# A decoder layer on eight cores: three PSUM copies on ScalarE, interleaved tokens, 72-column maxima products, and new orders on four engines

## The chip, the cores and the metric

The kernel runs on all 8 cores of one Trainium2 chip. Each core computes its own 128 tokens, without talking to the others. The metric is the device time in microseconds (us) of the slowest core. The engines of a core are TensorE (PE; its weight loads are shown as PEld), VectorE (DVE), ScalarE (ACT), GpSimd (POOL) and SyncE (SP), which here only issues transfers. Each engine runs its own instructions in the order of the program, and engines wait for each other by semaphores.

## The reference

One decoder layer with x of shape (4, 256, 256) and a context of shape (4, 256, 128); three residual steps, each followed by a layer norm. The cut below leaves out reshapes.

```python
# 1: differential attention, 16 heads, two maps per head, D = 8, causal
q = (x @ Wq.T) * D ** -0.5;  k = x @ Wk.T;  v = x @ Wv.T
attn = softmax(q @ k.T + causal)                 # 32 maps
out = (attn[:, 0] - lam * attn[:, 1]) @ v       # lam from exp(sum(lq * lk))
out = out * rsqrt(mean(out * out) + 1e-5) * g * (1 - LAMBDA_INIT)
x = layernorm(x + out @ Wo.T)
# 2: cross attention of the context with itself, applied to x over tokens' features
energy = (ctx @ xWq.T + bq) @ (ctx @ xWk.T + bk).T
x = layernorm(x + x @ softmax(energy).T)
# 3: feed-forward
x = layernorm(x + (silu(x @ Wg.T) * (x @ Wu.T)) @ Wd.T)
```

## The kernel before

**Tokens and cores.** Two cores share one sequence of 256 tokens. Core h owns the tokens of parity h, 64 in each half of the sequence. The keys and values are made for all 256 tokens on both cores. In `x_tr` (x transposed, features on partitions) each block of 128 tokens holds the 64 own tokens first and then the 64 others. The own tokens' columns are thus `x_tr[:, a, e, 0:HALF]`, and `own_gathered` copies them together into `x_own`.

**Stages on TensorE.** Nine warm-up matmuls; the projections of keys, queries, values and of the context; transposes of the stacked keys and queries (L598, L609), since every fp32 number is split into three bf16 parts that are stacked in the contraction. `scores(pair)` (L624, L626) makes the scores of two heads with the queries on partitions; VectorE takes their maxima from PSUM (L922, with the causal mask added). GpSimd splits the maxima into parts (`split_maxima`), and `maxima_transposed(quad)` (L640, L641) turns them with a product whose stationary operand has 12 columns (3 parts by 4 heads). ScalarE copies the result to `mT` (`maxima_out`). `scores_transposed(head)` (L656, L657, L662) makes the scores once more with the keys on partitions, and L662 subtracts the maxima and masks in the same accumulation. ScalarE takes the exponential (`prob_exp`, L445). `times_v(quad)` (L672) multiplies with v with 32-column stationary operands, `pv_transposed` (L680) turns the outcome, and `combine` on VectorE with `inverse_norms` on GpSimd (L347) makes the normalised heads.

**Cross attention.** `project_context`, `context_out` (ScalarE), `energy` (L583), `cross_maxima` (VectorE, L940), `cross_exp` (ScalarE, L404), `cross_inverse` (VectorE, L945), `cross_scaled` (GpSimd, L326 and L327, which sets `a_ready`), `cross_transposed` (TensorE, L687), `cross_out` (ScalarE). The mean-free map `mix` multiplies the own tokens (`residual_mixed`) and the output weights (`weights_mixed`).

**Feed-forward.** `gates`, `ups` and `down` on TensorE, with a tanh on ScalarE and products on VectorE. The first layer norm's deviation is only found while the gates run, and it is spread over partitions by `deviation_spread`.

**Copies out of PSUM.** `keys_out(quad)` brings a transposed key block to `k_tr`, `queries_out` a query block to `q_tr`, in two halves of 64 partitions (m = 0 and 1). Before, ScalarE makes keys 0 to 2 and the m = 1 query halves; VectorE makes keys 3 and the m = 0 halves of all three groups.

**Order.** Nothing is scheduled by a program: each engine's order is the list of calls at the end of its block. Every engine takes its instructions in that order, and a wait holds up all that stands behind it. The loads are all issued at the start, two on ScalarE's queue and the others on SyncE's.

Of the kernel before, what the change touches and what calls it, by code (L numbers as in the profile page):

```python
# [29 lines left out]
F32 = mybir.dt.float32  # L30
# [5 lines left out]
P = 128  # L36
# [3 lines left out]
HALF = OWN // 2  # L40
# [16 lines left out]
M_ROWS = PARTS * 4  # L57
V_COLS = 32
# [13 lines left out]
def decoder_layer(nc, xT, x, ctxT, wqT, wkT, wvT, woT, woN, small_in, xwT, wgT, wuT, wdT, unseen_in, pick_in, out):  # L72
    with ExitStack() as ctx:
# [7 lines left out]
        x_tr = sb("x_tr", [P, TB, EB, P])  # L81
# [30 lines left out]
        maxima = sb("maxima", [P, QUADS, 2, PARTS, 4])  # L112
# [21 lines left out]
        x_own = sb("x_own", [P, EB, OWN])  # L134
# [29 lines left out]
        a_centred, x_gathered = sem("a_centred"), sem("x_gathered")  # L164
# [26 lines left out]
        seen_zeros, later_made, later_zeros = sem("seen_zeros"), sem("later_made"), sem("later_zeros")  # L191
        lambda_ready, gated_ready, tilted_ready = sem("lambda_ready"), sem("gated_ready"), sem("tilted_ready")
# [23 lines left out]
        def blk(i):  # L216
            return slice(P * i, P * i + P)

# [55 lines left out]
        def _(pool):  # L274
# [13 lines left out]
            link(nc.gpsimd.memset(v_sb[:], 0.0))  # L288
            nc.gpsimd.memset(v_sb[:, :, :, DV:DV + 1], 1.0).then_inc(v_ones, 1)
# [39 lines left out]
            def own_gathered():  # L329
                pool.wait_ge(loaded["x_tr"], 16)  # L330
                own = x_tr[:].rearrange("p a e t -> p e a t")[:, :, :, 0:HALF]
                nc.gpsimd.tensor_copy(x_own[:].rearrange("p e (a t) -> p e a t", a=TB), own).then_inc(x_gathered, 1)

# [26 lines left out]
            nc.gpsimd.memset(mT[:], 0.0).then_inc(later_zeros, 1)  # L360
            stack_queries(1)
# [3 lines left out]
            gains_scaled()  # L365
            weights_scaled(0)
            split_maxima(0)
            later_masks()
            own_gathered()
            weights_scaled(1)  # L370
# [4 lines left out]
            split_maxima(3)  # L375
            inverse_norms(0)
            inverse_norms(1)
# [6 lines left out]
        def _(act):  # L384
# [22 lines left out]
            def queries_out(group):  # L407

                act.wait_ge(qT_ready, group + 1)
                heads, rows = QUERY_HEADS[group], slice(STACK, 2 * STACK)  # L410
                nc.scalar.activation(q_tr[rows, heads, :, 1].bitcast(F32), qT_banks[group][rows].rearrange("p (u a i) -> p u a i", a=TB, i=HALF // 2),
                                     ACT.Copy).then_inc(qT_out[group], 1)
# [82 lines left out]
            queries_out(0)  # L495
            keys_out(0)
            keys_out(1)
            context_out()
            keys_out(2)
            queries_out(1)  # L500
            cross_exp()
            queries_out(2)
            values_out()
            maxima_out(0)
            prob_exp(0)
# [9 lines left out]
            prob_exp(7)  # L515
            prob_exp(8)
            prob_exp(9)
            pv_copy(1)
            maxima_out(3)
            prob_exp(10)  # L520
            prob_exp(11)
            prob_exp(12)
            lambda_exp()
# [4 lines left out]
            pv_copy(3)  # L528
            heads_out(0)
            mixed_copy(0)  # L530
            mixed_copy(1)
            mixed_out_to_sbuf()
# [7 lines left out]
        def _(pe):  # L540
# [5 lines left out]
            def project_queries(half):  # L546

                pe.wait_ge(loaded[f"wq{half}"], 16)
                for e in range(EB):
                    for a in range(TB):  # L550
                        mm = nc.tensor.matmul(q_banks[half][HALF * a:HALF * a + HALF, 0:P], x_tr[:, a, e, 0:HALF],
                                              wq_sb[:, half, e], start=(e == 0), stop=(e == EB - 1), skip_group_check=True)
                mm.then_inc(q_proj, 1)

            def project_keys(half):
                pe.wait_ge(loaded["x_tr"], 16)
                pe.wait_ge(loaded[f"wk{half}"], 16)
                for tb in range(TB):
                    mm = matmuls(k_banks[half][:, blk(tb)],
                                 [(x_tr[:, tb, e], wk_sb[:, half, e]) for e in range(EB)])  # L560
                mm.then_inc(k_proj, 1)

            def project_v(i, e):
# [4 lines left out]
                mm = nc.tensor.matmul(v_bank[:, E * i:E * i + E], x_tr[:, i, e], wv_sb[:, e], start=(e == 0), stop=(e == EB - 1))  # L568
# [651 lines left out]
```

## Time and profile before

| | |
|---|---|
| runs | 54.62 and 55.63 us, median 55.12 |
| profiled execution | 54.68 us, span of its slowest core (core 7) 52.8 us |
| spans of the eight cores | 52.0 (core 1) to 52.8 us (cores 5 and 7) |
| TensorE | busy 45.7 us, 87% of the span, 381 instructions |
| VectorE | busy 32.5 us, 62%, 141 instructions |
| ScalarE | busy 22.8 us, 43%, 56 instructions |
| GpSimd | busy 18.9 us, 36%, 46 instructions |
| chain that ended last, by engine | PE 57%, POOL 18%, DMA 9%, DVE 6%, issue 3% |

Busy time counts an instruction from its start to its end. TensorE's matmuls are pipelined and their ends are modelled, so its speed is read from the distance between starts, not from durations. Idle time is shown with what ended it ("<-"). The chain that ended last is followed back from the last instruction, at each step to what released it. The span leaves out what lies around the first and the last instruction, here 54.68 - 52.8 = 1.9 us.

### The profile page before, as it was taken

Reading aid. Unit: us, or ns where it says so; the run is one execution under the profiler, and the core shown is the slowest. Engines: PE = TensorE matmul, PEld = TensorE weight load, DVE = VectorE, ACT = ScalarE, POOL = GpSimd, SP = SyncE. Lnnn points to the kernel's source line nnn. Section 1 sums busy time; section 2 is a strip of 40 time slices with the busy share of each in tenths; the row PEclk is TensorE's granted clock in tenths of the full one; section 3 lists DMA queues with packets and bytes.
Section 4 is the critical chain, followed back from the end, with each engine's and each line's share of the span. In section 5 each row is a group of like instructions: output and inputs, shape, how many; then the busy total and the mean of one; then the engine's idle time right before and its main releaser. Section 6 shows DMA issues by size and latency. Waiting matters only on the chain.

```text
span 52.8 us, 1140 instructions; the slowest of 8 cores (52.0 to 52.8 us)
## 1 busy us (share of the span) xinstructions
PE 45.7 (87%) x381; PEld 33.9 (64%) x381; DVE 32.5 (62%) x141; ACT 22.8 (43%) x56; POOL 18.9 (36%) x46
## 2 busy tenths in 40 slices
PE   4996889998999949999999999999999999996000
PEld 2330769787885736665586757668999999883000
DVE  2860089999999995984339877610852999303230
ACT  0730057748439637999399821463102440000000
POOL 4950001989989970303000298440042000000500
PEclk9999999999999999999999999999999999999999
DMA  0499499998999986000000000000000000000002
GB/s 0 47 253 182 142 285 212 312 348 313 317 366 335 329 310 254 37 0 0 0 0 12 0 6 0 0 0 0 0 0 0 12 0 0 0 0 0 0 7 99
DMA packets 2598, 5.52 MB, mean 104 GB/s; under 512 B 544, under 2 KB 1696, under 8 KB 2208
## 3 DMA queue, kind: packets, MB, share of 16 engines
q1 hardware_dynamic: 2304, 5.18, 32.8%
q10 hardware_dynamic: 288, 0.26, 1.8%
q8 instruction: 3, 0.05, 0.3%
q14 instruction: 3, 0.02, 0.1%
HBM read 5.31 MB, written 0.13 MB: 103 GB/s over the span
## 4 chain that ended last, share of the span: by engine, by line
PE 57%; POOL 18%; DMA 9%; DVE 6%; issue 3%; POOLq 1%
PE s_bank L700 11%; DMA wk_sb<-wkT 9%; PE t_bank L743 8%; PE s_bank L672 6%; PE t_bank L543 5%; PE s_bank L743 5%; PE t_bank L662 5%; PE t_bank L656 4%; POOL k_tm L293 4%; PE t_bank L700 4%; POOL q_tm L302 3%; PE s_bank L680 2%; POOL wo_sb L341 2%; POOL q_tm L301 2%; POOL e_sb L326 2%
## 5 line engine op out<-in xcount | busy, mean ns | idle before, releaser
L922 DVE CUSTOM_DVE_ANT_0 masked<-s_bank,seen_late 128x128 bf16<-128x128 f32 (+1 forms) x32 | 9.4, 347 | 0.8 <-PE s_bank L626 0.8
L445 ACT ACTIVATE prob<-t_bank 128x384 f32<-128x384 f32 x16 | 7.0, 482 | 1.4 <-PE t_bank L662 1.4
L347 POOL TENSOR_TENSOR rms<-ss,half_power 128x4 f32<-128x4 f32 x4 | 4.0, 1016 | 6.1 <-DVE ss L982 5.9
L662 PE MATMUL t_bank<-mT,pick_sb 128*128 128x384 bf16 x16 | 5.2, 326 | 0.0
L779 PE MATMUL s_bank<-const-bfloat16-1.0 128*128 128x512 bf16 x9 | 4.0, 629 | 0.8 <-PEq L1213 0.8
L656 PE MATMUL t_bank<-q_tr,k_tr 128*128 128x256 bf16 x16 | 4.4, 277 | 0.0
L700 PE MATMUL s_bank<-wd_sb,hT 128*128 128x256 f32 x16 | 3.6, 379 | 0.0
L356 POOL TENSOR_TENSOR var<-mv,eps 128x1 f32<-128x1 f32 x1 | 0.2, 189 | 9.3 <-DVE mv L1055 9.3
L657 PE MATMUL t_bank<-q_tr,k_tr 128*128 128x128 bf16 x16 | 3.5, 219 | 0.0
L626 PE MATMUL s_bank<-k_tr,q_tr 128*128 128x256 bf16 x16 | 3.5, 272 | 0.0
L672 PE MATMUL s_bank<-prob,v_sb 128*32 128x256 f32 (+1 forms) x64 | 3.4, 332 | 0.0
L226 POOL TENSOR_TENSOR maxima<-maxima 128x8 f32<-128x8 f32 x8 | 1.6, 199 | 4.6 <-DVE maxima L922 4.3
L700 PEld LDWEIGHTS s_bank<-wd_sb,hT 128*128 128x128 f32 x16 | 3.0, 190 | 0.4
L624 PE MATMUL s_bank<-k_tr,q_tr 128*128 128x128 bf16 x16 | 3.1, 219 | 0.0
L543 PEld LDWEIGHTS t_bank<-wk_sb,x_tr 128*128 128x128 f32 x16 | 1.9, 191 | 1.8 <-DMA x_tr<-xT 1.7
L543 PE MATMUL t_bank<-wk_sb,x_tr 128*128 128x128 f32 x16 | 2.3, 286 | 0.8 <-DMA wk_sb<-wkT 0.8
L300 POOL COPY q_tm<-q_f 128x192 bf16<-128x192 bf16 (+1 forms) x2 | 0.8, 425 | 5.8 <-DVE q_tm L899 5.6
L779 PEld LDWEIGHTS s_bank<-const-bfloat16-1.0 128*128 128x128 bf16 x9 | 1.2, 140 | 2.7 <-issue 2.7
L743 PE MATMUL t_bank<-u_tr,wu_sb 128*128 128x128 f32 x24 | 2.8, 275 | 0.0
L871 DVE TENSOR_SCALAR k_f<-t_bank 128x256 f32<-128x256 f32 x2 | 0.8, 420 | 3.2 <-PE t_bank L543 3.2
L394 ACT ACTIVATE k_tm<-k_f 128x384 bf16<-128x384 bf16 x2 | 1.0, 514 | 4.0 <-DVE k_f L871 4.0
L743 PEld LDWEIGHTS t_bank<-u_tr,wu_sb 128*128 128x128 f32 x24 | 2.8, 192 | 0.0
(144 smaller groups left out, 113.0 us busy)
## 6 DMA issues: line engine op xcount, KB each, us to landing
wg_sb<-wgT SPq DMA_DIRECT2D x1, 1024.0 KB, 10.4
wu_sb<-wuT SPq DMA_DIRECT2D x1, 1024.0 KB, 12.7
wd_sb<-wdT SPq DMA_DIRECT2D x1, 1024.0 KB, 14.7
x_tr<-xT SPq DMA_DIRECT2D x1, 256.0 KB, 4.5
wv_sb<-wvT SPq DMA_DIRECT2D x1, 256.0 KB, 6.6
wo_sb<-woT SPq DMA_DIRECT2D x1, 256.0 KB, 7.8
wo_by_out<-woN SPq DMA_DIRECT2D x1, 256.0 KB, 8.0
wk_sb<-wkT ACTq DMA_DIRECT2D x1, 128.0 KB, 4.7
```

The costliest lines, as they stand in the source:

```text
L347: nc.gpsimd.tensor_tensor(rms[:, quad], ss[:, quad], half_power[:], ALU.pow).then_inc(rms_ready, 1)
L445: nc.scalar.activation(prob[:, unit].rearrange("p m c -> p (m c)"), st_banks[unit][:, 0:2 * MAP], ACT.Exp, scale=SCALING).then_inc(exp_don ...
L543: mm = nc.tensor.matmul(out_ap, lhsT, rhs, start=(n == 0), stop=(n == len(pairs) - 1))
L626: mm = nc.tensor.matmul(bank[:, P:3 * P], q_tr[:, head, 1].rearrange("p m i -> p (m i)"), k_tr[:, head].rearrange("p b k -> p (b k)"), sta ...
L656: nc.tensor.matmul(to[:, :, 0:TB], k_tr[:, head, 0], q_tr[:, head].rearrange("p a m i -> p m a i"), start=True, stop=False, skip_group_che ...
L657: nc.tensor.matmul(to[:, :, TB], k_tr[:, head, 1], q_tr[:, head, 1], start=False, stop=False, skip_group_check=True)
L662: nc.tensor.matmul(bank, pick_sb[:, head % 4], mT[:, head // 4 % 2].rearrange("p m c -> p (m c)"), start=False, stop=True, skip_group_chec ...
L672: mm = nc.tensor.matmul(to[:, :, queries], v_sb[:, kb, 4 * quad + j], prob[:, 4 * quad + j, :, cols], start=(kb == 0), stop=(kb == 1), ski ...
L700: return nc.tensor.matmul(out_ap, lhsT, rhs, start=start, stop=stop, skip_group_check=True)
L743: mm = nc.tensor.matmul(bank, w[:, e, blk(tile)], u_tr[:, e], start=(e == 0), stop=(e == EB - 1))
L779: nc.tensor.matmul(warm_bank, nc.const_aps.tensor(1.0, [P, P], BF16), nc.const_aps.tensor(1.0, [P, 512], BF16), start=True, stop=True)
L922: ins = nc.vector.tensor_tensor_reduce(masked[:, j, cols], s_bank[:, j, cols], mask, 1.0, LOWEST, ALU.add, ALU.max, maxima[:, pair // 2, l ...
```

## The change and its diff

1. **Copies.** `keys_out(3)` and the m = 0 halves of query groups 1 and 2 move from VectorE to ScalarE. `queries_out` on ScalarE takes m as an argument. VectorE keeps `queries_out(0, 0)`.
2. **Tokens.** In each block own tokens and the others alternate, and `x_tr` is laid out feature block first. `own_tokens(e)` takes every second column, 128 of them. The query projection is then two matmuls of 128 stationary columns for each half of the features, in place of four of 64; `residual_mixed` reads `x_tr` directly, and `own_gathered` is gone. The masks follow the new key order.
3. **Maxima.** The stationary operand of `maxima_transposed` has 72 columns in place of 12; the 60 more are zeros, written once by GpSimd. ScalarE still copies 12 rows.
4. **Orders.** All four engines' lists change.

```diff
+M_COLS = 72
-        maxima = sb("maxima", [P, QUADS, 2, PARTS, 4])
+        maxima = sb("maxima", [P, QUADS, 2, M_COLS // 4, 4])
+        def own_tokens(e):
+            return x_tr[:, e].rearrange("p a t -> p (a t)")[:, 0::2]
+            nc.gpsimd.memset(maxima[:, :, :, PARTS:], 0.0).then_inc(rows_zeroed, 1)
...
-                for e in range(EB):
-                    for a in range(TB):
-                        mm = nc.tensor.matmul(q_banks[half][HALF * a:HALF * a + HALF, 0:P], x_tr[:, a, e, 0:HALF],
-                                              wq_sb[:, half, e], start=(e == 0), stop=(e == EB - 1), skip_group_check=True)
+                mm = matmuls(q_banks[half][:, 0:P], [(own_tokens(e), wq_sb[:, half, e]) for e in range(EB)])
...
-                to = mT_bank[0:M_ROWS, 0:2 * MAP].rearrange("p (m a i) -> p m a i", m=2, a=3)
+                to = mT_bank[0:M_COLS, 0:2 * MAP].rearrange("p (m a i) -> p m a i", m=2, a=3)
...
-                add(u_bank[:, 0:E], x_own[:, n], mix[:, n], start=(n == 0))
+                add(u_bank[:, 0:E], own_tokens(n), mix[:, n], start=(n == 0))
```

The orders, at the places that matter for what follows. A further one: on TensorE `project_context` now stands ahead of `scores(0)` and `energy` ahead of `scores(1)`; before, both stood one call or more behind.

GpSimd, from the last key part (L293, L299) to the first two `cross_scaled` instructions. Before:

```order
L293 COPY k_tm<-k_r 128x16x3x8
L336 TENSOR_SCALAR g_scaled<-small 128x2 [waits in_small]
L341 TENSOR_SCALAR wo_sb<-wo_sb,small 128x256 [waits in_small,in_wo]
L226 TENSOR_TENSOR maxima<-maxima 128x2x4 [waits s_max]
L226 TENSOR_TENSOR maxima<-maxima 128x2x4 [waits m_step]
L308 COPY mT<-seen_late 128x4x2x64 [waits later_zeros,in_unseen]
L332 COPY x_own<-x_tr 128x256 [waits in_x_tr]
L341 TENSOR_SCALAR wo_sb<-wo_sb,small 128x256 [waits in_small,in_wo]
L326 TENSOR_SCALAR e_sb<-e_sb,erec 128x256 [waits e_exp,e_inverse]
L327 TENSOR_TENSOR e_sb<-e_sb,ident 128x128 [waits pool_step]
```

Of the change:

```order
L299 COPY k_tm<-k_r 128x16x3x8
L231 TENSOR_TENSOR maxima<-maxima 128x2x4 [waits s_max]
L231 TENSOR_TENSOR maxima<-maxima 128x2x4 [waits m_step]
L332 TENSOR_SCALAR e_sb<-e_sb,erec 128x256 [waits e_exp,e_inverse]
L333 TENSOR_TENSOR e_sb<-e_sb,ident 128x128 [waits pool_step]
```

The mask copy to `mT` went to the start of the program, the weights' scaling behind the last maxima split, the gains' behind the first `inverse_norms`, and the gathering is gone.

ScalarE, from the key block copies to the first exponential of the attention (L445). L398 is `keys_out`, L411 `queries_out`, L419 `context_out`, L404 `cross_exp`, L424 `values_out`, L440 `maxima_out`. Before:

```order
L411 ACTIVATE q_tr<-s_bank 64x8x32 [waits qT_ready]
L398 ACTIVATE k_tr<-s_bank 128x512 [waits kT_ready] x2
L419 ACTIVATE qkx<-t_bank,small 128x256 [waits in_small,x_proj]
L419 ACTIVATE qkx<-t_bank,small 128x256
L398 ACTIVATE k_tr<-t_bank 128x512 [waits kT_ready]
L411 ACTIVATE q_tr<-t_bank 64x8x32 [waits qT_ready]
L404 ACTIVATE e_sb,esum<-t_bank,neg_emax 128x256 [waits e_max]
L404 ACTIVATE e_sb,esum<-t_bank,neg_emax 128x256
L411 ACTIVATE q_tr<-t_bank 64x16x32 [waits qT_ready]
L424 ACTIVATE v_sb<-t_bank 128x32x16 [waits v_ones,v_proj]
L440 ACTIVATE mT<-t_bank 12x384 [waits later_made,mT_ready]
L445 ACTIVATE prob<-t_bank 128x384 [waits st_ready]
```

Of the change:

```order
L419 ACTIVATE qkx<-t_bank,small 128x256 [waits in_small,x_proj]
L419 ACTIVATE qkx<-t_bank,small 128x256
L398 ACTIVATE k_tr<-s_bank 128x512 [waits kT_ready]
L411 ACTIVATE q_tr<-t_bank 64x8x32 [waits qT_ready] x2
L398 ACTIVATE k_tr<-t_bank 128x512 [waits kT_ready]
L404 ACTIVATE e_sb,esum<-t_bank,neg_emax 128x256 [waits e_max]
L404 ACTIVATE e_sb,esum<-t_bank,neg_emax 128x256
L411 ACTIVATE q_tr<-t_bank 64x16x32 [waits qT_ready] x2
L424 ACTIVATE v_sb<-t_bank 128x32x16 [waits v_ones,v_proj]
L440 ACTIVATE mT<-t_bank 12x384 [waits later_made,mT_ready]
L398 ACTIVATE k_tr<-t_bank 128x512 [waits kT_ready]
L445 ACTIVATE prob<-t_bank 128x384 [waits st_ready]
```

Two query copies and the last key copy have come in, the context's pair stands ahead of the second key block, and ahead of it only one key and one query copy remain.

ScalarE, around the copy of the second `times_v` (L459). Before:

```order
L440 ACTIVATE mT<-t_bank 12x384 [waits st_ready,mT_ready]
L445 ACTIVATE prob<-t_bank 128x384 [waits st_ready] x4
L459 ACTIVATE pv_sb<-s_bank 128x256 [waits pv_ready]
L440 ACTIVATE mT<-t_bank 12x384 [waits st_ready,mT_ready]
L445 ACTIVATE prob<-t_bank 128x384 [waits st_ready] x3
```

Of the change:

```order
L440 ACTIVATE mT<-t_bank 12x384 [waits st_ready,mT_ready]
L445 ACTIVATE prob<-t_bank 128x384 [waits st_ready] x2
L459 ACTIVATE pv_sb<-s_bank 128x256 [waits pv_ready]
L445 ACTIVATE prob<-t_bank 128x384 [waits st_ready] x2
L440 ACTIVATE mT<-t_bank 12x384 [waits st_ready,mT_ready]
```

The copy moved ahead of two exponentials. On TensorE the first two `times_v` stand together now, ahead of the ninth head's transposed scores; before, the ninth and the tenth head stood ahead of the first and the second. VectorE's list takes the row maximum behind the first pair of maxima and the reciprocal behind the second; before, behind the second and the third.

## Rows read from the trace of the kernel before

**Rows 1.** the chain that ended last, core 7: start us, us, engine, output, line

```profile
8.86 0.34 POOL q_tm L300
...
19.06 0.66 PE t_bank L687 x4
...
35.12 0.31 PE s_bank L712
...
48.27 0.45 DVE stats L1054
```

**Rows 2.** the same chain of core 1

```profile
18.25 0.66 PE t_bank L687 x4
...
47.46 0.44 DVE stats L1054
```

**Rows 3.** timeline, GpSimd and TensorE, 15 to 19 us: start us, us, instruction, [idle before]

```profile
15.18 0.48 POOL L226 TENSOR_TENSOR maxima<-maxima 128x8 f32<-128x8 f32 x2
...
15.60 0.61 POOL L308 COPY mT<-seen_late 128x512 bf16<-128x512 bf16 x1
...
16.54 0.48 POOL L341 TENSOR_SCALAR wo_sb<-wo_sb,small 128x256 f32<-128x256 f32 x1
...
16.99 0.48 POOL L326 TENSOR_SCALAR e_sb<-e_sb,erec 128x256 f32<-128x256 f32 x1
...
19.06 0.66 PE L687 MATMUL t_bank<-ident,e_sb 128*128 128x128 f32 x4 [0.72 <-POOL e_sb L327]
```

**Rows 4.** timeline, the energy chain over TensorE, ScalarE and VectorE

```profile
10.83 1.03 PE L577 MATMUL t_bank<-ctx_tr,xw_sb 128*128 128x256 f32 x4
...
11.90 0.47 ACT L419 ACTIVATE qkx<-t_bank,small 128x256 f32<-128x256 f32 x1 [0.88 <-PE t_bank L577]
...
14.46 0.68 DVE L940 TENSOR_REDUCE neg_emax<-t_bank 128x2 f32<-128x512 f32 x1
...
15.17 0.47 ACT L404 ACTIVATE e_sb<-t_bank,neg_emax 128x256 f32<-128x256 f32 x1 [1.50 <-DVE neg_emax L940]
...
16.23 0.17 DVE L945 RECIPROCAL erec<-esum 128x2 f32<-128x2 f32 x1
```

**Rows 5.** timeline, issue of the context's load

```profile
3.04 0.43 SPq L252 DMA_DIRECT2D ctx_tr<-ctxT  x1
```

**Rows 6.** DMA issues: transfer, queue, size, median us from issue to landing

```profile
ctx_tr<-ctxT SPq DMA_DIRECT2D x1, 128.0 KB, 5.3
```

**Rows 7.** groups of instructions by shape: busy us, mean ns

```profile
L910 DVE COPY q_tr<-t_bank 64x512 f32<-64x512 f32 x1 | 0.7, 661 | 0.0
...
L398 ACT ACTIVATE k_tr<-t_bank 128x512 f32<-128x512 f32 x1 | 0.6, 598 | 0.0
...
L910 DVE COPY q_tr<-t_bank 64x256 f32<-64x256 f32 x1 | 0.4, 410 | 0.0
```

**Rows 8.** page, costliest groups: busy us, mean ns, idle before

```profile
L922 DVE CUSTOM_DVE_ANT_0 masked<-s_bank,seen_late 128x128 bf16<-128x128 f32 (+1 forms) x32 | 9.4, 347 | 0.8 <-PE s_bank L626 0.8
```

**Rows 9.** timeline, TensorE around a full and around a 12-column product

```profile
21.20 0.27 PE L626 MATMUL s_bank<-k_tr,q_tr 128*128 128x256 bf16 x1
21.32 0.28 PE L656 MATMUL t_bank<-q_tr,k_tr 128*128 128x256 bf16 x1
...
22.61 0.27 PE L626 MATMUL s_bank<-k_tr,q_tr 128*128 128x256 bf16 x1
22.81 0.22 PE L640 MATMUL t_bank<-ident_bf,maxima 128*12 128x128 bf16 x1
22.87 0.27 PE L641 MATMUL t_bank<-ident_bf,maxima 128*12 128x256 bf16 x1
23.08 0.28 PE L656 MATMUL t_bank<-q_tr,k_tr 128*128 128x256 bf16 x1
```

**Rows 10.** timeline, ScalarE's second exponential and its last two

```profile
20.77 0.49 ACT L445 ACTIVATE prob<-t_bank 128x384 f32<-128x384 f32 x1 [0.18 <-PE t_bank L662]
...
29.50 0.87 ACT L445 ACTIVATE prob<-t_bank 128x384 f32<-128x384 f32 x2
```

More of the change, by code:

```diff
@@ L360, in _ @@
             nc.gpsimd.memset(mT[:], 0.0).then_inc(later_zeros, 1)
+            later_masks()
             stack_queries(1)
@@ L375, in _ @@
             split_maxima(3)
+            weights_scaled(0)
+            weights_scaled(1)
             inverse_norms(0)
+            gains_scaled()
             inverse_norms(1)
@@ L494, in _ @@
             first_keys(1)
-            queries_out(0)
             keys_out(0)
+            queries_out(0, 1)
+            context_out()
             keys_out(1)
-            context_out()
+            queries_out(1, 1)
+            queries_out(1, 0)
             keys_out(2)
-            queries_out(1)
             cross_exp()
-            queries_out(2)
+            queries_out(2, 1)
+            queries_out(2, 0)
             values_out()
             maxima_out(0)
+            keys_out(3)
             prob_exp(0)
@@ L528, in _ @@
             pv_copy(3)
+            mixed_copy(0)
             heads_out(0)
-            mixed_copy(0)
+            mixed_out_to_sbuf()
             mixed_copy(1)
-            mixed_out_to_sbuf()
             heads_out(1)
@@ L559, in project_keys @@
                     mm = matmuls(k_banks[half][:, blk(tb)],
-                                 [(x_tr[:, tb, e], wk_sb[:, half, e]) for e in range(EB)])
+                                 [(x_tr[:, e, tb], wk_sb[:, half, e]) for e in range(EB)])
                 mm.then_inc(k_proj, 1)
@@ L817, in _ @@
             scores_transposed(7)
+            times_v(0)
+            times_v(1)
             scores_transposed(8)
-            times_v(0)
             scores_transposed(9)
-            times_v(1)
             maxima_transposed(3)
@@ L825, in _ @@
             scores_transposed(11)
+            pv_transposed(1)
             scores_transposed(12)
-            pv_transposed(1)
             scores_transposed(13)
@@ L831, in _ @@
             scores_transposed(15)
+            pv_transposed(2)
             residual_mixed(0)
-            pv_transposed(2)
             times_v(3)
@@ L846, in _ @@
             gates(0)
+            gates(2)
             gates(1)
-            gates(2)
             deviation_spread()
@@ L1113, in _ @@
             combine(1, 3)
+            combine(2, 0)
             combine(1, 4)
-            combine(2, 0)
             combine(2, 1)
```

92 lines of the change are left out of this document (38 added, 54 removed).

## The prediction

> **What bounds the kernel now.** I read the chain of waits first. From 19.06 us on it is TensorE almost without a break, to the statistics at 48.27 [rows 1]; before 19.06 it runs over GpSimd. On core 1 the same two events stand at 18.25 and 47.46 [rows 2]: 29.2 us apart on both cores, although the first is 0.8 us earlier. So everything behind the four transposes of `cross_transposed` (L687) is rigid, and their start decides when a core ends. The timeline shows what they wait for: TensorE idles 0.72 us for GpSimd's `e_sb`, and GpSimd did four things ahead of `e_sb` that nobody needs then (`later_masks` and `own_gathered`, 0.94 together from 15.60 to 16.54, and `weights_scaled`, 0.48 each time; the small `gains_scaled` stands there too) [rows 3]. So there are two ways to gain: start L687 earlier, or shorten what follows.
>
> **The start of L687.** It needs `a_ready` from GpSimd, and TensorE must have got there. Three chains meet.
>
> GpSimd: its scaling starts at 16.99 and ends at the start of L687, 2.07 us later [rows 3]. It needs `e_inverse`, ready 0.17 behind 16.23 [rows 4]. In the new order the removed steps no longer stand between; then the energy chain decides. That chain before: context projection 10.83, `context_out` 11.90, row maximum 14.46, `cross_exp` 15.17, reciprocal 16.23 [rows 4]. Now the projection is issued ahead of the first scores. Its inputs are there: issued at 3.04, landed 5.3 later, at 8.3 [rows 5, 6]. TensorE's query transposes wait for the same event as GpSimd's 8.86 [rows 1] and then pass four tiles, so the projection can start near 9.2, 1.6 earlier than 10.83; ScalarE first makes one key copy (0.60 [rows 7]) and one query copy, so I place `context_out` at 10.3, also 1.6 earlier. The row maximum then is bound by VectorE: it moves ahead of the second pair of maxima (9.4 us for 8 pairs, 1.17 a pair [rows 8]), of a query copy of 0.41 [rows 7] that leaves VectorE, and of one key part, which I take as long as that copy. 14.46 - 1.17 - 0.41 - 0.41 = 12.5, say 12.7. ScalarE has to fit `keys_out(2)` in ahead of the exponentials; its key block comes out of TensorE near 12.7, so the exponentials start at 13.35 instead of 15.17. They take 1.06 to the reciprocal [rows 4]: it is done near 14.6. GpSimd still stacks queries and keys until about 14.5 and splits the first maxima (0.48 [rows 3]), to 15.0. 15.0 + 2.07 gives 17.0 for `a_ready`, 2.0 earlier.
>
> VectorE: the two query copies (0.66 and 0.41) and the last key copy (about 0.6, by ScalarE's row [rows 7]) leave it, some 1.7 us ahead of the fourth pair. The reciprocal can stall it a little at 14.5, since it now stands behind the second pair. Pairs at 14.6 + 0.41 for the key part, then 1.17 for the third and 1.17 for the fourth, give the fourth pair done near 17.3.
>
> ScalarE takes those three copies: 0.60 plus two query copies, which I price at no more than VectorE's 0.41 and 0.66, 1.6 together. 14.4 (exponentials) + 1.2 for two copies + 0.6 for the values + 0.47 for the first maxima product gives 16.8. This frees TensorE for the first transposed scores, which end at 17.2. So L687 starts at 17.2: **-1.86 us**. Three engines arrive within 0.5 us of each other, so no single error of 0.3 us upsets this.
>
> Other edits ahead of this point cost nothing: the query projections with 128 columns in place of two times 64 are half as many matmuls, and the key block behind them is wanted by VectorE only near 9.0; the zeroing of 60 columns of `maxima` and `later_masks` lie where GpSimd has nothing to do until 8.86 [rows 1].
>
> **The stretch behind it.** On TensorE a step into or out of a product with few columns costs time. A 256-column matmul is followed after 0.12 by another full one, but after 0.20 by the 12-column product; and that one's 256 columns take 0.21 until the next full matmul [rows 9]: about 0.09 each way. Behind L687 I count 12 such steps before (three maxima products, four `times_v`, the third product touching the second `times_v`) and 6 now: the maxima products have 72 columns, and the first two `times_v` stand together. 6 x 0.09 is 0.55 us less TensorE work. That 72 columns count as full no row shows. Its bounds: no gain at all (then only the two joined steps save, 0.2), or all of it; I take all, as the row nearest in kind (the 128-column one) says. The Trainium skill, in TensorEngine Tiling (Array Packing), Key Properties, says that a change of tiling mode drains the engine, with column tiles of 32, 64 and 128; the 0.09 agrees. The same skill, TensorE: Matmul & The Clock Gate, LDWEIGHTS (loading the stationary operand), has load time grow with columns, 60 more columns then being 50 ns each; eight loads would be an estimated 0.4 us lost, and the time 53.6. The rows show such loads lying under the matmul ahead, so I leave it out.
>
> This saving is not paid out, as ScalarE paces here. From its second exponential (20.77) to the end of its last (29.50 + 0.87) it takes 9.60 us [rows 10], with the same instructions in both orders. Ahead of the first exponential it now has `keys_out(3)` (0.60), but L687 finishes 17.65, and `cross_out` and this exponential follow as before; I place the second exponential at 18.75 (-2.0). In the new order the copy of the second `times_v` stands ahead of the ninth exponential, and that `times_v` needs the eighth: ScalarE idles about 1.1 there, against about 0.75 before. So the last exponential ends at 28.7, -1.65. The path on (last `times_v`, `pv_transposed`, the combine, GpSimd's power, the head transposes at 35.12 [rows 1]) holds the same work; I place that transpose at 33.5, -1.6. `mixed_copy(1)` now stands behind `mixed_out_to_sbuf` on ScalarE and delays the last head copy by about 0.1. The FFN's new orders (gates 0, 2, 1, 3; both tilts first; the residual sum earlier) move nothing: TensorE has 32 matmuls of gates and as many of ups to hide them.
>
> **The sum.** -1.86 (L687) - 0.55 (fewer steps) + 0.8 (ScalarE's pace takes that back and 0.25 more) + 0.1 (the copy order) = -1.5. The profiled execution took 54.68 with a span of 52.8. 54.68 - 1.5 = **53.2 us**, 3.5% below the median of 55.12 and 2.7% below the profiled run. The median is of two runs, 54.62 and 55.63, and I take the lower as the normal one.
>
> **Rivals.**
> *ScalarE or VectorE gives half of it back.* Each now has an in-order wait on the other: VectorE's reciprocal waits for the exponentials, which stand behind `keys_out(2)`. If the exponentials come 0.9 later than I say (the cores' inputs land at different times), the pairs of maxima and all behind them come 0.9 later: 53.2 + 0.9 = 54.1. For it speaks that three engines meet within 0.5; against, that core 1 and core 7 differ by only 0.8 in all.
> *TensorE gets its saving too.* If ScalarE idles no more than before, 0.25 comes back and half of the 0.55: 52.7.
> *Nothing changes.* If L687 starts early but the second exponential does not, as keys, queries and values all queue on ScalarE, the 1.6 us of copies cancel the 1.5: 54.8. For it: ScalarE's 9.60 us [rows 10] are nearly filled; against: the copies fall where it waits, ahead of `cross_exp` and of L687.
> *Slower.* `project_context` stands ahead of the first scores on TensorE, whose order is fixed. With inputs at 8.3 there is 0.9 us of slack. Each us of landing past 9.2 costs a us of everything: landing at 12.0 would cost 2.8, less 1.5, and give 56.0. It decides from 10.7 on; rows 5 and 6 speak against it.
>
> **Numbers.** Forecast with its neighbours (52.6 to 53.8) 0.50; TensorE's saving 0.10; half given back 0.20; nothing 0.13; slower 0.07. Two per cent is about what a measurement can tell from no change, here 54.0. The forecast, the faster case and a third of the second are under it: 0.67 faster; 0.26 within; 0.07 slower. The range 52.4 to 54.4 leaves out a part of "nothing", the slower case and a little at the low end.
>
> **What would show it.** L687 at 17.0 to 17.5 with no wait for `e_sb`; the row maximum near 12.7, the reciprocal near 14.6; the fourth pair done near 17.3; the matmul behind a 72-column product starting 0.11 after its 256 columns (0.2 would refute that term); the second exponential near 18.8, the last ended near 28.7; the distance from L687 to the final statistics 29.4 to 29.6 against 29.2. I am wrong if that distance grows past 30, or if L687 starts after 18.

## The result, and the profile after

| | before | changed |
|---|---|---|
| median of all runs | 55.35 us (10) | 54.12 us (11) |
| ratio of times | 1 | 0.966 (95% interval 0.961 to 0.971) |
| profiled execution, time / slowest span | 54.68 / 52.8 us | 53.6 / 51.6 us |
| TensorE / VectorE / ScalarE busy | 45.7 / 32.5 / 22.8 us | 44.7 / 31.8 / 23.7 us |

The change makes the kernel 3.4% faster, 1.9 us by the ratio. The medians stand only 2.2% apart because in six of the changed kernel's runs one or two cores ended 1 to 6 us behind the others, at a granted clock of 0.84 in one of them (58.47 us) and of 0.98 to 0.99 in the other five (54.12 to 54.68 us), and the ratio leaves such runs of both kernels out. The forecast was 53.2 us; the other runs of the changed kernel lie between 52.70 and 53.27.

The chain that ended last, on core 7 of the kernel before, begins with the first key clamp (start us, us, engine, output, line):

```profile
6.63 0.44 DVE k_f L871
```

The same chain in the changed kernel, core 7. It answers to [rows 1]:

```profile
0.72 4.33 DMA wk_sb<-wkT
...
17.38 0.64 PE t_bank L688 x4
...
30.09 0.33 PE s_bank L712
...
33.21 0.11 PE s_bank L712
...
46.22 0.44 DVE stats L1049
```

GpSimd is gone from its part ahead of the transposes. The cross transposes (now L688) start 1.7 us earlier than on core 7 before, the second head transpose (33.21) 1.9 earlier than 35.12, the final statistics 2.05 earlier than 48.27. But core 7 is not the core that sets the time. On core 0, the slowest, the chain begins elsewhere:

```profile
1.63 6.38 DMA wq_sb<-wqT
...
8.05 1.63 PE t_bank L546 x12
...
18.33 0.64 PE t_bank L688 x4
...
47.17 0.44 DVE stats L1049
```

Its second query weights landed at 8.0, and the transposes start at 18.33: 0.95 later than on core 7. What follows is rigid again: 28.84 us on both cores by these rows, where it was 29.2 [rows 1, 2].

The energy chain and GpSimd on core 7, timeline (start us, us, instruction, idle before). It answers to [rows 3, 4]:

```profile
9.30 1.08 PE L577 MATMUL t_bank<-ctx_tr,xw_sb 128*128 128x256 f32 x4
...
10.42 0.84 ACT L419 ACTIVATE qkx<-t_bank,small 128x256 f32<-128x256 f32 x2 [0.41 <-PE t_bank L577]
...
12.48 0.69 DVE L935 TENSOR_REDUCE neg_emax<-t_bank 128x2 f32<-128x512 f32 x1
...
13.42 0.47 ACT L404 ACTIVATE e_sb<-t_bank,neg_emax 128x256 f32<-128x256 f32 x1
...
14.47 0.17 DVE L940 RECIPROCAL erec<-esum 128x2 f32<-128x2 f32 x1
14.54 0.75 POOL L231 TENSOR_TENSOR maxima<-maxima 128x8 f32<-128x8 f32 x2 [0.42 <-DVE maxima L917]
15.28 0.48 POOL L332 TENSOR_SCALAR e_sb<-e_sb,erec 128x256 f32<-128x256 f32 x1
...
17.35 0.42 PEld L688 LDWEIGHTS t_bank<-ident,e_sb 128*128 128x128 f32 x4 [0.25 <-POOL e_sb L333]
```

Each event stands within 0.3 us of the place that the prediction gave it. Between the reciprocal and the scaling only the maxima split is left. One event that the prediction named came later than that: the fourth pair of maxima was done at 17.66, not near 17.3. The fifth scores stand behind the transposes on TensorE, so this held up nothing here.

TensorE around a maxima product, core 7, answering to [rows 9]:

```profile
20.80 0.27 PE L626 MATMUL s_bank<-k_tr,q_tr 128*128 128x256 bf16 x1
20.91 0.22 PE L641 MATMUL t_bank<-ident_bf,maxima 128*72 128x128 bf16 x1
20.97 0.27 PE L642 MATMUL t_bank<-ident_bf,maxima 128*72 128x256 bf16 x1
21.08 0.27 PE L657 MATMUL t_bank<-q_tr,k_tr 128*128 128x256 bf16 x1
```

The product with 72 columns starts 0.11 behind the full one, and the next full one 0.11 behind its 256 columns; with 12 columns these were 0.20 and 0.21.

ScalarE from its second exponential to its last, core 7, answering to [rows 10]:

```profile
18.77 0.49 ACT L445 ACTIVATE prob<-t_bank 128x384 f32<-128x384 f32 x1
...
23.48 0.38 ACT L459 ACTIVATE pv_sb<-s_bank 128x256 f32<-128x256 f32 x1 [0.98 <-PE s_bank L673]
...
26.94 0.38 ACT L459 ACTIVATE pv_sb<-s_bank 128x256 f32<-128x256 f32 x1 [0.27 <-PE s_bank L673]
27.34 0.87 ACT L445 ACTIVATE prob<-t_bank 128x384 f32<-128x384 f32 x2
```

From 18.77 to 28.21 these are 9.44 us, where the prediction had 9.9 to 10. And the second exponential stands 18.77 - 17.35 = 1.42 behind the transposes, where it was 20.77 - 19.06 = 1.71.

### The profile page after: what moved, and what is told of

Its sections match the earlier page's. It is cut to its first block, busy times and chain, and to the rows that moved or that the text cites. A ratio compares the mean times of both kernels' runs of the same rounds, so it can differ in the third digit from the quotient of the medians.

```text
span 51.6 us, 1124 instructions; the slowest of 8 cores (50.3 to 51.6 us)
## 1 busy us (share of the span) xinstructions
PE 44.7 (87%) x373; PEld 35.1 (68%) x373; DVE 31.8 (62%) x138; ACT 23.7 (46%) x59; POOL 19.1 (37%) x46
## 3 DMA queue, kind: packets, MB, share of 16 engines
q1 hardware_dynamic: 2304, 5.18, 31.7%
## 4 chain that ended last, share of the span: by engine, by line
PE 74%; DMA 12%; DVE 2%; ACT 2%; SPq 2%; POOLq 1%; issue 1%; POOL 0%
DMA wq_sb<-wqT 12%; PE s_bank L701 11%; PE t_bank L743 9%; PE t_bank L546 7%; PE s_bank L673 6%; PE s_bank L743 5%; PE t_bank L663 5%; PE t_bank L701 4%; PE t_bank L657 4%; PE t_bank L568 3%; PE s_bank L626 3%; PE s_bank L681 2%; PE s_bank L624 2%; PE t_bank L583 2%; PE t_bank L577 2%; PE t_bank L598 2%
## 5 line engine op out<-in xcount | busy, mean ns | idle before, releaser
L445 ACT ACTIVATE prob<-t_bank 128x384 f32<-128x384 f32 x16 | 6.9, 478 | 0.3 <-PE t_bank L663 0.2
L673 PEld LDWEIGHTS s_bank<-prob,v_sb 128*32 128x32 f32 x64 | 1.7, 109 | 1.6 <-ACT prob L445 0.6
L546 PE MATMUL t_bank<-wq_sb,x_tr 128*128 128x128 f32 x8 | 1.5, 308 | 1.5 <-DMA wq_sb<-wqT 1.5
L917 DVE DVE_READ_ACCUMULATOR2_ANT maxima<- 128x1 f32 x32 | 2.7, 83 | 0.0
L546 PEld LDWEIGHTS t_bank<-wk_sb,x_tr 128*128 128x128 f32 x16 | 2.4, 217 | 0.4 <-DMA x_tr<-xT 0.3
L1057 DVE MEMSET q_tr<- 64x1024 uint32 x2 | 1.8, 912 | 1.3 <-PEq L1205 1.0
```

The costliest lines, as they stand in the source:

```text
L445: nc.scalar.activation(prob[:, unit].rearrange("p m c -> p (m c)"), st_banks[unit][:, 0:2 * MAP], ACT.Exp, scale=SCALING).then_inc(exp_don ...
L546: mm = nc.tensor.matmul(out_ap, lhsT, rhs, start=(n == 0), stop=(n == len(pairs) - 1))
L673: mm = nc.tensor.matmul(to[:, :, queries], v_sb[:, kb, 4 * quad + j], prob[:, 4 * quad + j, :, cols], start=(kb == 0), stop=(kb == 1), ski ...
L917: ins = nc.vector.tensor_tensor_reduce(masked[:, j, cols], s_bank[:, j, cols], mask, 1.0, LOWEST, ALU.add, ALU.max, maxima[:, pair // 2, l ...
```

## The experiments

The theory: the time splits into three stretches, each with its own cause. (a) From the first key clamp to the context projection: TensorE's order. (b) From there to the cross transposes: the energy chain, then GpSimd. (c) From the transposes to the final statistics: TensorE's work, with its steps at products of few columns, as far as ScalarE lets it. The rivals: ScalarE alone paces (c), so that the columns pay nothing; GpSimd or the energy chain alone decides (b); the three copies gain nothing. The stretches are read from the profiles of all eight cores; times are the ratio to the kernel before.

| run | (a) us | (b) us | (c) us | ratio, 95% interval |
|---|---|---|---|---|
| before | 4.20 to 4.31 | 8.22 | 29.21 | 1 |
| changed | 2.67 to 4.33 | 8.08 | 28.87 | 0.966 (0.961 to 0.971) |
| m12 | 2.69 to 3.28 | 8.17 | 29.20 | 0.974 (0.969 to 0.980) |
| copies_dve | 2.45 to 3.24 | 8.65 | 29.57 | 0.986 (0.980 to 0.993) |
| pv_apart | 2.66 to 4.46 | 8.08 | 29.06 | 0.975 (0.969 to 0.981) |
| pool_before | 2.45 to 3.98 | 9.22 | 28.73 | 0.987 (0.982 to 0.992) |
| energy_late | 4.36 to 4.81 | 7.53 | 28.82 | 0.993 (0.987 to 0.998) |
| b_m72 | 4.20 to 4.21 | 8.22 | 28.96 | 0.994 (0.990 to 0.998) |
| b_pool | 4.20 to 5.22 | 7.74 | 29.21 | 0.995 (0.992 to 0.998) |
| keys_first | 3.19 to 3.41 | 8.00 | 28.87 | 0.976 (0.969 to 0.983) |
| after_again | 2.56 to 4.18 | 8.07 | 28.87 | 0.971 (0.965 to 0.977) |
| gains_early | 2.45 to 3.30 | 8.04 | 28.73 | 0.963 (0.956 to 0.970) |
| both | 2.98 to 3.41 | 7.98 | 28.73 | 0.973 (0.968 to 0.977) |
| q64 | 2.67 to 3.57 | 8.07 | 28.87 | 0.970 (0.964 to 0.976) |

(b) and (c) are medians over the cores; within a run the cores differ by at most 0.1 in (c), mostly by 0.02. In (b) single cores stand apart, up to 8.83 in m12 and 8.69 in the run both: there ScalarE's `context_out` waited for the load of `small`. A ratio rests on two to six runs of that kernel, so the stretches tell more of small differences than the ratios do.

What spreads (a) is in part GpSimd's mask copy to `mT` (L314), which the change put at the start of the program. It runs once its load has landed, and then mostly beside VectorE's splitting of keys and queries. Core 7 of the changed kernel, and core 0 of pool_before (below), which has the mask copy late:

```profile
6.85 0.61 POOL L314 COPY mT<-seen_late 128x512 bf16<-128x512 bf16 x1 [3.01 <-DMA seen_late<-unseen_in]
6.88 0.86 DVE L884 TENSOR_TENSOR k_r<-k_f 128x256 f32<-128x256 f32 x1
```

```profile
6.80 0.42 DVE L884 TENSOR_TENSOR k_r<-k_f 128x256 f32<-128x256 f32 x1
```

In the eleven profiles with the mask copy first, at least half of the cores have one such VectorE instruction that takes 0.1 to 0.45 longer than alone; in the three with the copy late (before, b_m72, pool_before) no core has one. In the new order of TensorE and with the weights in time (a) is 2.45 without such an overlap and up to 2.9 with it.

**m12: 12 columns again.**

```diff
-                part = [upper(maxima[:, quad, a].rearrange("p n j -> p (n j)")) for a in range(2)]
-                to = mT_bank[0:M_COLS, 0:2 * MAP].rearrange("p (m a i) -> p m a i", m=2, a=3)
+                part = [upper(maxima[:, quad, a, 0:PARTS].rearrange("p n j -> p (n j)")) for a in range(2)]
+                to = mT_bank[0:M_ROWS, 0:2 * MAP].rearrange("p (m a i) -> p m a i", m=2, a=3)
```

> The changed kernel with 12 stationary columns again in the maxima products; the zero rows stay. The theory that each step into or out of a product with few columns costs 0.09 us on TensorE: the 256 columns of the product are again followed after 0.20 in place of 0.11, six such steps stand behind the start of the cross transposes (L688), and the distance from them to the final statistics grows from 28.85 by up to 0.55, to 29.4. The rival, which my prediction held, that ScalarE paces this stretch: 28.85 to 29.0, no change of the time beyond 0.1 us.

The third maxima product on core 7:

```profile
20.39 0.27 PE L626 MATMUL s_bank<-k_tr,q_tr 128*128 128x256 bf16 x1
20.60 0.22 PE L641 MATMUL t_bank<-ident_bf,maxima 128*12 128x128 bf16 x1
20.66 0.27 PE L642 MATMUL t_bank<-ident_bf,maxima 128*12 128x256 bf16 x1
20.86 0.28 PE L657 MATMUL t_bank<-q_tr,k_tr 128*128 128x256 bf16 x1
```

0.21 and 0.20 are back, and with nothing else changed (c) grows by 0.33 and (b) by 0.09. Six steps of 0.09 would be 0.54 in (c), so most of them show in the time. The other 0.2 is hidden, I think by ScalarE's pace, but no run shows by what. The rival's "28.85 to 29.0" is refuted.

The weight loads (PEld) show where a step comes from. The first row is of m12, at the product above; the second of the changed kernel, at 20.91 in its rows above:

```profile
20.59 0.08 PEld L641 LDWEIGHTS t_bank<-ident_bf,maxima 128*12 128x12 bf16 x1 [0.16 <-issue]
20.81 0.11 PEld L641 LDWEIGHTS t_bank<-ident_bf,maxima 128*72 128x72 bf16 x1
```

With 72 columns the load starts 0.10 ahead of its own matmul and lies under the one before. With 12 it starts only with its own matmul, after 0.16 without a load. So TensorE doesn't prepare the next product ahead across the step. The Trainium skill, TensorEngine Tiling (Array Packing), Key Properties, says that a change of tiling mode drains the engine, and its section Tiling Modes lists 32, 64 and 128 as the widths of a tile. By that rule 72 columns fit only the full width, and the trace agrees: they cost no step, where 12 cost 0.09 on each side. No run tried a width between 32 and 72, so the width at which the step goes away is not measured.

**b_m72: the kernel before with 72 columns, nothing else** (the maxima product and the zeroed tile of the change, applied to the kernel before).

```diff
-        maxima = sb("maxima", [P, QUADS, 2, PARTS, 4])
+        maxima = sb("maxima", [P, QUADS, 2, M_COLS // 4, 4])
...
+            nc.gpsimd.memset(maxima[:, :, :, PARTS:], 0.0).then_inc(rows_zeroed, 1)
...
-                to = mT_bank[0:M_ROWS, 0:2 * MAP].rearrange("p (m a i) -> p m a i", m=2, a=3)
+                to = mT_bank[0:M_COLS, 0:2 * MAP].rearrange("p (m a i) -> p m a i", m=2, a=3)
```

> The kernel before with 72 stationary columns in the maxima products and nothing else. By the theory of steps at 0.09: the distance from the cross transposes (L687) to the final statistics falls from 29.2 by 0.4 to 0.5 (two products with two steps each, the third with one), to 28.75. By the rival that ScalarE paces: no change beyond 0.1.

(c) falls by 0.25, to 28.96, and the time by 0.6%, 0.3 us. The sign is the theory's; the size is between half and two thirds of the five steps counted. The columns thus pay alone too, and a little more where the rest of the change stands beside them.

**pv_apart: the first two times_v apart again.**

```diff
+            scores_transposed(8)
             times_v(0)
-            times_v(1)
-            scores_transposed(8)
             scores_transposed(9)
+            times_v(1)
...
-            pv_copy(1)
             prob_exp(8)
             prob_exp(9)
+            pv_copy(1)
```

> The changed kernel with the first two times_v apart again (behind the ninth and the tenth head) and their ScalarE copy behind the tenth exponential. If grouping saves two steps of 0.09 on TensorE, the distance from the cross transposes to the final statistics grows by 0.2, to 29.05. If ScalarE's idle time of about 1 us ahead of that copy is what grouping costs, as I predicted, the distance shrinks by 0.2 to 0.3, to 28.6.

(c) grows by 0.19, two steps of 0.09. ScalarE's waits in this order, core 7:

```profile
24.05 0.49 ACT L445 ACTIVATE prob<-t_bank 128x384 f32<-128x384 f32 x1 [0.61 <-PE t_bank L663]
24.87 0.38 ACT L459 ACTIVATE pv_sb<-s_bank 128x256 f32<-128x256 f32 x1 [0.33 <-PE s_bank L673]
```

0.61 + 0.33 is 0.94 of waiting, against the 0.98 of the changed kernel. In the kernel before, core 7, it is 0.62 + 0.33:

```profile
25.49 0.49 ACT L445 ACTIVATE prob<-t_bank 128x384 f32<-128x384 f32 x1 [0.62 <-PE t_bank L662]
26.31 0.38 ACT L459 ACTIVATE pv_sb<-s_bank 128x256 f32<-128x256 f32 x1 [0.33 <-PE s_bank L672]
```

The grouping did not cost ScalarE the extra idle time that I had charged it; the wait was there before, in two pieces.

**copies_dve: the three copies on VectorE again**, at their places of before among the maxima.

```diff
             queries_out(1, 1)
-            queries_out(1, 0)
...
             queries_out(2, 1)
-            queries_out(2, 0)
...
             maxima_out(0)
-            keys_out(3)
...
             early_maxima(1)
+            queries_out(1, 0)
...
             key_part2(3)
+            queries_out(2, 0)
...
             late_maxima(3)
+            keys_out(3)
```

> The changed kernel with the three copies on VectorE again, at their places among the maxima of before. The theory that VectorE was the late one: the fourth pair of maxima ends 1.7 us later, the fifth scores wait, and the cross transposes or what is behind them come later by 0.5 to 1.5. The rival that ScalarE is no less loaded: no change, or a little faster (0 to -0.3), since keys_out(3) no longer stands ahead of the first exponential.

(b) grows by 0.57, (c) by 0.70, together 1.27; the time by 2%. On core 7 two of the copies stand among the maxima, and TensorE waits for VectorE's maxima as it does nowhere in the changed kernel:

```profile
15.04 0.68 DVE L907 COPY q_tr<-t_bank 64x512 f32<-64x512 f32 x1
...
18.16 0.69 DVE L901 COPY k_tr<-t_bank 128x512 f32<-128x512 f32 x1
```

```profile
20.10 0.22 PE L621 MATMUL s_bank<-k_tr,q_tr 128*128 128x128 bf16 x1 [0.27 <-DVE maxima L919]
```

The rival that ScalarE is no less loaded is refuted. Of the edits taken back one at a time this one moves (c) most. What the edits are worth in (c) doesn't add up: 0.33, 0.19 and 0.70 make 1.22, and the whole change gains 0.34. Each is measured with the others in place; in the kernel before, with its later transposes, the copies probably cost less, but no run moved them alone there.

**pool_before: GpSimd's order of before in the changed kernel.**

```diff
-            later_masks()
...
+            gains_scaled()
+            weights_scaled(0)
             split_maxima(0)
+            later_masks()
+            weights_scaled(1)
             cross_scaled(0)
...
-            weights_scaled(0)
-            weights_scaled(1)
             inverse_norms(0)
-            gains_scaled()
             inverse_norms(1)
```

> The changed kernel with GpSimd's order of before (mask copy, gains and weights again ahead of the cross scaling; the gathering stays out). The theory that clearing GpSimd pays: 1.76 us of steps stand ahead again, of which GpSimd's waits hide about 0.6; the cross transposes start 0.9 to 1.3 us later than 17.65 (median of the cores) and the time grows by as much. The rival that the energy chain alone decides the start: less than 0.3.

GpSimd and TensorE on core 1:

```profile
14.63 0.64 POOL L231 TENSOR_TENSOR maxima<-maxima 128x8 f32<-128x8 f32 x2
15.22 0.61 POOL L314 COPY mT<-seen_late 128x512 bf16<-128x512 bf16 x1
15.81 0.48 POOL L342 TENSOR_SCALAR wo_sb<-wo_sb,small 128x256 f32<-128x256 f32 x1
16.27 0.48 POOL L332 TENSOR_SCALAR e_sb<-e_sb,erec 128x256 f32<-128x256 f32 x1
```

```profile
18.33 0.66 PE L688 MATMUL t_bank<-ident,e_sb 128*128 128x128 f32 x4 [1.15 <-POOL e_sb L333]
```

TensorE waits 1.15 there and (b) grows by 1.14; the ratio grows by 2.1%, 1.15 us. Both are in the expected band. The start itself, by which the band was stated, is 18.33 by the median of the cores, only 0.7 later than 17.62, since (a) is shorter here without the mask copy beside VectorE. (c) however is 0.14 shorter, which led to gains_early below.

**b_pool: the kernel before with GpSimd cleared, nothing else** (the mask copy first; gathering, weights and gains behind the last split).

```diff
+            later_masks()
...
-            gains_scaled()
-            weights_scaled(0)
             split_maxima(0)
-            later_masks()
-            own_gathered()
-            weights_scaled(1)
             cross_scaled(0)
...
+            own_gathered()
+            weights_scaled(0)
+            weights_scaled(1)
             inverse_norms(0)
+            gains_scaled()
```

> The kernel before with GpSimd's order cleared ahead of the cross scaling (mask copy first, gathering, weights and gains behind the last maxima split), and nothing else. TensorE waited 0.72 us there for GpSimd; GpSimd's reciprocal was ready 0.6 before it used it. By the theory that clearing pays alone: the cross transposes start 0.5 to 0.75 earlier than 18.8 (median of the cores), and the time falls by as much. By the rival that it needs the earlier energy too: less than 0.2.

(b) falls by 0.48, and the start by 0.5, the low end. The time falls by only 0.5%, 0.3 us, which misses the band: (a) grew on seven of the eight cores, to a median of 4.60, mostly by the mask copy beside VectorE. On core 5 GpSimd now waits for the reciprocal:

```profile
16.24 0.48 POOL L326 TENSOR_SCALAR e_sb<-e_sb,erec 128x256 f32<-128x256 f32 x1 [1.40 <-DVE erec L945]
```

Cleared alone, GpSimd gains only until the energy chain binds, and the mask copy, moved to the start, takes part of that back.

**energy_late: the energy chain at its places of before, in the changed kernel** (TensorE's part of the edit; ScalarE's and VectorE's follow it).

```diff
-            project_context()
-            scores(0)
             keys_transposed(1)
             queries_transposed(1)
-            energy()
-            keys_transposed(2)
+            scores(0)
+            project_context()
             scores(1)
+            keys_transposed(2)
+            energy()
```

> The changed kernel with the context projection, its copy, the energy and the row maximum at their places of before on TensorE, ScalarE and VectorE. If the energy chain decides when the cross transposes start, they start 1.0 to 1.5 us later than 17.65 (median of the cores) and the time grows by as much. If GpSimd or ScalarE decide it, less than 0.4.

(a) grows from 2.9 with weights in time to 4.7, (b) shrinks by 0.55, since the other work is done by then: behind the key clamp the transposes come about 1.3 later than on the cores with weights in time, and 1.1 later by the medians. In the start itself, 18.5 against 17.6 by the medians of the cores, it is 0.9, just under the band, because the query weights landed later in the changed kernel's profile. The loss of 2.6% is the largest of all: of the gain of 3.4% it leaves 0.7. Clearing GpSimd gave 0.5% to the kernel before; the two together give more than that, as each uncovers the other. The energy chain's new order alone, in the kernel before, was not run.

**q64: the query projection with 64 columns.**

```diff
-                mm = matmuls(q_banks[half][:, 0:P], [(own_tokens(e), wq_sb[:, half, e]) for e in range(EB)])
+                for e in range(EB):
+                    for a in range(TB):
+                        mm = nc.tensor.matmul(q_banks[half][HALF * a:HALF * a + HALF, 0:P], x_tr[:, e, a, 0::2],
+                                              wq_sb[:, half, e], start=(e == 0), stop=(e == EB - 1), skip_group_check=True)
```

> The changed kernel with the query projection in four matmuls of 64 stationary columns for each half (tokens still interleaved). By the theory of steps and of twice the matmuls: TensorE takes 0.2 to 0.3 longer for each half; with query weights in time the context projection starts up to 0.4 later (3.3 behind the first key clamp in place of 2.9). By my prediction, that this costs nothing ahead of 9 us: 2.9 and no change of the time.

(a) is 2.86 on two cores whose weights were in time, as in the changed kernel (the mask copy costs 0.4 of it in both); (b), (c) and the time do not move. The wider query projection buys nothing on the path; interleaving the tokens only makes `own_gathered` unnecessary.

**keys_first and both: the second keys ahead of the second queries.**

```diff
-            project_queries(1)
             project_keys(1)
             keys_transposed(0)
             queries_transposed(0)
+            project_queries(1)
```

> The changed kernel with the second query projection behind the second key projection and the first transposes, as before. In the changed kernel's profile the slowest core waited 0.33 us more for the second query weights with the keys queued behind. If that exposure costs time: 0.1 to 0.5 us faster than the changed kernel, the slowest core most. If not: within 0.1, or up to 0.3 slower, as the transposes then hold up the context projection by 0.44.

> The changed kernel with the gains early and the second query projection behind the first transposes. If late query weights are a cost of the changed order: the distance from the first key clamp to the context projection varies less over the cores, and the slowest core gains; 0.2 to 0.5 us faster than the changed kernel. If not: 0.14 from the gains, and up to 0.3 slower by the projection that stands ahead of the context's.

TensorE on core 0 of the changed kernel waits twice for query weights:

```profile
6.99 0.74 PE L546 MATMUL t_bank<-wq_sb,x_tr 128*128 128x128 f32 x4 [1.16 <-DMA wq_sb<-wqT]
8.05 0.74 PE L546 MATMUL t_bank<-wq_sb,x_tr 128*128 128x128 f32 x4 [0.33 <-DMA wq_sb<-wqT]
```

Those weights landed 5.8 and 6.4 us after their issue (core 7: 5.0 and 4.8). The same happened on one core of after_again (1.61 of waiting, (a) 4.18) and of pv_apart (1.89, (a) 4.46). With the keys first, (a) is 3.2 to 3.4 on nearly every core in place of 2.6 to 4.3. It does shield the slowest core, but costs the others about 0.4. On one chip both has 0.973 (0.968 to 0.977), after_again 0.971 (0.965 to 0.977): no gain. So the gain I hoped for is not there, and the run both has no better ratio than gains_early (0.963), which keeps the second queries ahead.

**gains_early, and the changed kernel again.**

```diff
+            gains_scaled()
             weights_scaled(0)
             weights_scaled(1)
             inverse_norms(0)
-            gains_scaled()
             inverse_norms(1)
```

> The changed kernel itself again, to stand beside the next three on one chip. From its first profile: 8.1 us from the context projection to the cross transposes, 28.87 from them to the final statistics; time 0.961 to 0.971 of the kernel before.

> The changed kernel with gains_scaled on GpSimd ahead of weights_scaled, in place of between the first two inverse_norms. With GpSimd's order of before the distance from the cross transposes to the final statistics was 28.73 in place of 28.87. If that 0.14 is the gains standing ahead of the second power: 28.73 here too, 0.14 us faster. If it is something else (the weights): 28.87.

In the changed kernel, core 1, the gains stand between two powers of the chain to the heads:

```profile
27.77 1.03 POOL L348 TENSOR_TENSOR rms<-ss,half_power 128x4 f32<-128x4 f32 x1 [3.60 <-DVE ss L977]
28.79 0.28 POOL L337 TENSOR_SCALAR g_scaled<-small 128x2 f32<-128x2 f32 x1
29.04 1.98 POOL L348 TENSOR_TENSOR rms<-ss,half_power 128x4 f32<-128x4 f32 x2
```

Moved, (c) is 28.73 on all eight cores (28.72 to 28.73), 0.14 less, as in pool_before. The ratio is 0.963 (0.956 to 0.970) against 0.971 (0.965 to 0.977) of the changed kernel beside it. The intervals overlap, and the first ratio rests on two runs of gains_early, so the time alone doesn't show a gain; the stretch does. By (b) and (c) together it is 0.2 shorter than the changed kernel.

## Why the prediction was right, point by point

*The start of L687/L688 decides, and what follows is rigid.* Right: (c) is the same on all cores of a run, to 0.02 mostly, in every kernel here. What moves a core as a whole lies ahead of it.

*The three chains meet near 17.2.* Right on cores whose weights were in time. Core 7: row maximum 12.48 (I had 12.7), reciprocal 14.47 (14.6), the end of GpSimd's scaling 17.30 (17.0), of ScalarE's first maxima copy 16.80 (16.8, though my four terms add up to 16.67), transposes 17.35 (17.2). VectorE was the late one, with the fourth pair at 17.66 (17.3). Both halves of the argument hold alone: putting GpSimd's steps back costs 1.14 in (b), putting the energy chain back about 1.25, putting the copies back 0.57.

*"Other edits ahead of this point cost nothing."* Here a step failed. I priced the query projections by their matmuls and not by their loads. Both now stand ahead of the second keys, and TensorE waits for whichever comes last. On core 0 this made (a) 4.33 in place of 2.87, more than all that the new order had saved there. Over the cores the median start moved from 18.8 to 17.6, -1.2 in place of -1.86, and core 0's from 19.04 to 18.30, -0.7. In after_again, where only one core waited long, the median start is 17.0, -1.8: the size of this loss changes from run to run. By q64 the matmuls themselves are indeed free. I also put the mask copy at nothing because GpSimd is idle then. It is VectorE that pays, 0.1 to 0.45 us on most cores.

*"6 x 0.09 is 0.55 us less TensorE work", with 72 columns counting as full.* The size per step is right to 0.01, and 72 columns do count as full.

*"This saving is not paid out, as ScalarE paces here."* This step failed, and with it the +0.8 of the sum. Measured, (c) changed by -0.34, to 28.87, where the sum has -0.55 + 0.8 + 0.1 = +0.35 and I had written 29.4 to 29.6. The columns (0.33, m12) and the grouping (0.19, pv_apart) are mostly paid out. I had let ScalarE's idle time at the second `times_v` copy grow from 0.75 to 1.1; it was 0.95 before, in two pieces (0.62 and 0.33), and is 0.98 now. From its second exponential to its last ScalarE takes 9.44, less than the 9.60 of before and not the 9.9 to 10 that I had. I had also placed the second exponential 1.55 behind the transposes; it comes 1.42 behind, against 1.71 before, as `maxima_transposed(1)` no longer stands ahead of its scores.

*The sum.* -1.5 forecast. By the medians of the cores, -1.2 at the start and -0.34 behind it make -1.5; in after_again they are -1.8 and -0.34, -2.2. By the ratio of times it is -1.9, and -1.6 in after_again. So the nearness of the number is partly luck: the stretch behind the start gains 0.7 more than I summed in every run, and the start gains less than I said, by 0 to 0.7, depending on when the query weights land.

*The rivals.* "Half given back" named late inputs as what speaks for it. They did come late, on half the cores of the first profile, but by another path than the one described: the query weights ahead of the keys, not the context. "TensorE gets its saving too" happened in part. "Nothing changes" is refuted: the second exponential did start early, at 18.77 for 20.77, and taking the copies off ScalarE again costs 2% (copies_dve). The slower case (a late context) occurred only in small: on core 0 of pv_apart and cores 2 and 3 of pool_before the context landed at 9.1 to 9.2, and the projection waited 0.3 to 0.4 us for it. No profile has it near 10.7.

## What to carry to other kernels

Where a stretch of the program takes the same time on every core, measure the distance between two of its instructions: here it resolves 0.02 us where medians of runs resolve 0.5. Moving an instruction to where its own engine is idle is not yet free: look at what the other engines do at that moment. Before moving a matmul ahead of others on an in-order engine, look at the spread of landing times of its operands over all the cores and not only at the core on the page. And a small product between full ones can be worth padding with zero columns: here from 12 to 72, for 0.25 us in the kernel before and 0.33 in the changed one.

## What the runs showed of the hardware that I had not expected

The same load of 128 KB, the second query weights, issued at 1.63, landed between 4.0 and 6.4 us later on different cores of two profiled executions, and the slowest core was another one in each. Padding a stationary operand from 12 to 72 columns makes TensorE faster, by 0.09 on each side, and the load itself does not show: the next full matmul starts 0.11 behind.

A core can also be late before the first key clamp. In the profile of gains_early cores 5 and 7 ended at 52.3 us, the others at 50.0 to 50.4. Core 7:

```profile
5.49 2.04 PE L546 MATMUL t_bank<-wk_sb,x_tr 128*128 128x128 f32 x8 [0.73 <-DMA wk_sb<-wkT]
```

The same eight matmuls took 1.20 on core 7 of the changed kernel, starting at 5.18. Here they start 0.21 apart in place of 0.11, and so do the ones behind them until about 9.4, and the first key clamp comes at 7.57 in place of 6.42. One core of copies_dve and one of pv_apart show the same. In smaller form it is common: on core 0 of after_again the distance falls from 0.21 to 0.11 at 6.4. The profile lists a granted clock of 1.00 for these stretches, so why the pace is halved stays open.

GpSimd's first maxima split took 0.75 in the changed kernel and 0.48 before [rows 3]; in the changed kernel VectorE's two-input subtraction `key_part2(3)` runs beside it, on core 7:

```profile
14.55 0.40 DVE L888 TENSOR_TENSOR k_tm<-k_r 128x256 bf16<-128x256 f32 x1
```

In pool_before both fall differently on different cores. On core 5 the split comes behind the subtraction, which is over at 14.97, and takes 0.47 again; on the seven other cores they overlap, and it takes 0.64 to 0.75:

```profile
15.29 0.47 POOL L231 TENSOR_TENSOR maxima<-maxima 128x8 f32<-128x8 f32 x2
```

The Trainium skill, SBUF — State Buffer, "SBUF: two separate sides", says that GpSimd and a VectorE instruction with two SBUF inputs take one shared port pair in turn, the later one waiting for the whole instruction. The trace agrees here, with 0.27 of difference, and at the mask copy, where it is VectorE's instruction that takes 0.44 longer.
